# Causal heads: two PSUM banks for the side products and two for the maxima, instead of one and three

## The diff under test

The maxima alternate between banks 4 and 5 and wait for the block two before; the side events alternate between banks 3 and 6 and wait for the side event two before. The order of events is the same.

```diff
-RING, SIDE, OUT = (4, 5, 6), 3, 7
+RING, SIDE, OUT = (4, 5), (3, 6), 7
...
-    ring_bank = lambda x: core.psum[RING[sch.turn[x] % len(RING)] if x[0] == "M" else SIDE]
+    ring_bank = lambda x: core.psum[(RING if x[0] == "M" else SIDE)[sch.turn[x] % 2]]
...
                 if x[0] == "M":
                     if t >= len(RING):
                         pe.wait_ge(s["m_read"], t + 1 - len(RING))
-                elif t >= 1:
-                    old = sch.side[t - 1]
+                elif t >= len(SIDE):
+                    old = sch.side[t - len(SIDE)]
                     pe.wait_ge(released[old[0]], sch.rank[old])
                 return ring_bank(x)
```

## The computation

```python
sx = einsum('bsh,ndh->bnsd', x, hl_w) + hl_b
q = einsum('bnsd,neod->bneso', sx, wq); k = einsum('bnsd,nod->bnso', sx, wk); v = einsum('bnsd,nod->bnso', sx, wv)
scores = einsum('bnesd,bntd->bnest', q, k) * d ** 0.5 + causal
att = softmax(scores, axis=-1)
qkv = einsum('bnest,bntd->bnesd', att, v)
gs = softmax(einsum('bnsf,nef->bnse', out, gate_w) + gate_b, axis=-1)
mixed = einsum('bnsed,bnse->bnsd', ..., gs)
hn = layernorm(mixed + resid, ln_g, ln_b)
...
```

## Where the time went without the edit

| what | value |
|---|---|
| time, median of 3 runs | 5067.87 us (5054.1 to 5068.64) |
| the profiled execution's own time | 5068.65 us |
| its span in the profile | 5066.9 us |
| mean granted TensorE clock | 0.95 |
| PE busy | 4407.2 us, 87% |
| DVE busy | 3414.5 us, 67% |
| ACT busy | 2907.1 us, 57% |
| maxima, line 2100, DVE | 2304 blocks, 1376.5 us, mean 641 ns |
| exponentials, line 1900, ACT | 2304 blocks, 1136.5 us, mean 563 ns |

### One profiled run, no edit

One profiled execution on the slowest core, in us unless ns is written; L12 is line 12 of the kernel. 1 busy time (PEld: TensorE's weight loads), 2 busy tenths in 40 slices (PEclk: granted clock), 3 DMA queues, 4 the chain that ended last, 5 costly groups with the idle time before them and its releaser, 6 DMA issues. The chain is left out here.

```text
span 5066.9 us, 81939 instructions
## 1 busy us (share of the span) xinstructions
PE 4407.2 (87%) x29008; PEld 2568.5 (51%) x29008; DVE 3414.5 (67%) x5380; ACT 2907.1 (57%) x4561; POOL 1137.2 (22%) x1938
## 2 busy tenths in 40 slices
PE   7778879967999999999999999989758878785998
PEld 3666668853333333333333333333358875574665
DVE  8885669965656666656655666656289976886554
ACT  6654467745565566666666665555445654564555
POOL 6100000013322112232133221444300000003555
PEclk9998999988999999999999999999879998897999
DMA  2660124410000000000000000000034410491000
GB/s 92 244 241 0 55 95 166 166 54 1 1 1 1 1 1 1 1 1 1 1 1 1 1 1 1 1 1 1 1 150 166 166 63 0 189 331 44 0 0 17
DMA packets 33685, 285.75 MB, mean 56 GB/s; under 512 B 5989, under 2 KB 14069, under 8 KB 16810
## 3 DMA queue, kind: packets, MB, share of 16 engines
q1 hardware_dynamic: 33450, 282.82, 15.2%
HBM read 280.71 MB, written 2.10 MB: 56 GB/s over the span
## 5 line engine op out<-in xcount | busy, mean ns | idle before, releaser
L2100 DVE TENSOR_REDUCE l1f_pm<-banks 128x1 f32<-128x512 f32 (+3 forms) x2304 | 1376.5, 641 | 764.3 <-PE banks L1758 459.5
L1900 ACT ACTIVATE l1f_PT<-banks 128x512 f32<-128x512 f32 (+3 forms) x2304 | 1136.5, 563 | 829.9 <-PE banks L1784 621.8
L1800 PE MATMUL banks<-l1f_PT,l1f_V 128*64 128x512 f32 (+3 forms) x4608 | 1052.5, 578 | 0.0
L1758 PE MATMUL banks<-l1f_kT,l1f_qT 96*128 96x512 f16 (+3 forms) x2304 | 776.2, 368 | 19.0 <-DVE l1f_pm L2100 14.9
L1784 PE MATMUL banks<-l1f_qT,l1f_kT 99*128 99x512 f16 (+3 forms) x2304 | 690.7, 366 | 20.9 <-ACT l1f_PT L1900 18.9
L1800 PEld LDWEIGHTS banks<-l1f_PT,l1f_V 128*64 128x64 f32 x4608 | 283.0, 137 | 507.4 <-issue 257.1
L1758 PEld LDWEIGHTS banks<-l1f_kT,l1f_qT 96*128 96x128 f16 x2304 | 224.8, 99 | 474.1 <-DVE l1f_pm L2100 211.7
L1784 PEld LDWEIGHTS banks<-l1f_qT,l1f_kT 99*128 99x128 f16 x2304 | 216.2, 98 | 257.0 <-ACT l1f_PT L1900 139.4
L1342 PE MATMUL banks<-l2g_R,l2a_PT 128*128 128x129 f32 x2048 | 257.9, 279 | 31.4 <-ACT l2a_PT L1273 27.7
L1342 PEld LDWEIGHTS banks<-l2g_R,l2a_PT 128*128 128x128 f32 x2048 | 241.0, 193 | 44.8 <-ACT l2a_PT L1273 38.4
L1342 PE MATMUL banks<-l1g_R,l1a_PT 128*128 128x129 f32 x2048 | 252.3, 276 | 11.1 <-PE banks L1327 9.0
(11 more groups left out here) (449 smaller groups left out, 7906.8 us busy)
## 6 DMA issues: line engine op xcount, KB each, us to landing
l0a_tiles<-adjT_dram SPq DMA_DIRECT2D x32, 2048.0 KB, 8.1
l1a_tiles<-adj_dram SPq DMA_DIRECT2D x32, 2048.0 KB, 8.0
l2a_tiles<-adj_dram SPq DMA_DIRECT2D x32, 2048.0 KB, 8.0
l3a_tiles<-adjT_dram SPq DMA_DIRECT2D x32, 2048.0 KB, 8.2
l3f_w<-L_ffn_w_dram SPq DMA_DIRECT2D x2, 1364.0 KB
out_dram<-x_nat SPq DMA_DIRECT2D x1, 2048.0 KB, 8.7
l2f_w<-L_ffn_expert_w_dram SPq DMA_DIRECT2D x3, 384.0 KB, 5.4
l0f_w<-L_ffn_W_dram SPq DMA_DIRECT2D x1, 1024.0 KB, 5.6
```

The costliest lines, as they stand in the source:

```text
L1758: last = nc.tensor.matmul(bank[:, 0:width], h.qT[0:STACK, u // QS % QBUFS, e, r * P:(r + 1) * P], h.kT[0:STACK, n % 2, c * GW:c * GW + wid ...
L1800: last = nc.tensor.matmul(core.psum[OUT][ee * VW:(ee + 1) * VW, lo:GW], h.V[:, n % 2, j, :], h.PT[:, k % SLOTS, ee, lo:GW], start=(j == 0) ...
L1900: nc.scalar.activation(h.PT[:, k % SLOTS, ee, lo:GW], core.psum[b % SCORE_BANKS][:, lo:GW], ACT.Exp, scale=ROOT).then_inc(s["exped"], 1)
L2100: nc.vector.tensor_reduce(h.pm[:, r, c:c + 1], ring_bank(x)[:, 0:width], AX.X, ALU.max).then_inc(s["m_read"], 1)
```

## On the chip

Run time went up by 2.6%.

The kernel takes 5196.12 us (median of 4 runs, 5195.89 to 5206.07) against 5067.45 us before: 129 us more, a ratio of 1.0264 with a 95% interval of 1.0248 to 1.0279. The forecast was 5220 us, 5130 to 5310.

The account below looks back on a forecast made before the run. TensorE's in-order queue was taken as the bound. The sum 5068 + 115 + 120 - 70 = 5233 us was lowered to a forecast of 5220 us for overlapping stalls, range 5130 to 5310; slower by over 0.3% had chance 0.89.

Parts of the forecast that it names:

- TensorE is the bound there, so a stall is paid in full: Where the change acts, TensorE's in-order queue was taken as the bound: busy 480 of 500 us, VectorE 311, clock 0.99.
- The second score block in a row waits out the rest of VectorE's read of the one two before: With two banks, 0.25 us left per period after 0.05 hidden; 576 periods, four in five with full blocks: +115 us.
- Where VectorE first does the output turned back, a gate or a closing maximum, the third block waits longer: Third score block behind VectorE's other work: 1.3 us net for 64 O, 0.4 us for about 100 smaller: +120 us.
- The side products' waits were 80 us and 70 of them would be saved: TensorE's waits on readers of the side bank sum to about 80 us over the stage; 70 us taken as saved.
- The two kinds of stall overlap a little: Stalls of the two kinds overlap, so the forecast was put at 5220 us instead of the sum, 5233 us.
- The rival, all 80 us saved and only 40 lost, 5030 us: Small stalls absorbed by less waiting for ScalarE, burst after O only moves waits: about 5030 us; faster by over 0.3%: 0.07.

## Afterwards

### Why the prediction was right, but for one term of its sum

Main cause of the outcome: with two PSUM banks instead of three for the score blocks whose row maxima VectorE takes, TensorE's in-order queue stands still until VectorE has read the block two before. Taking the third bank away alone cost 231 us (5301 against 5070). Giving the bank to the side products (projections, turned maxima, gates) as a second one saved 105 us of that (5196). The net of the change is +129 us (5196 against 5067; the kernel before ran at 5067 and at 5070 us on the two occasions). Of the 231 us, 27 are not waiting: with a single bank for the side products left beside the two, the granted clock fell more often, and multiplications with V ran at the lower level; 26 of the 105 us are these same 27 given back.

- **TensorE is the bound there, so a stall is paid in full.** Right. Between 2000 and 2500 us it was busy 480 of 500 us before, and 467 after with 4.5% fewer matmuls in the same time (2378 against 2489), at a granted clock of 1.00 and 0.99. With VectorE's reads cut from 642 to 279 ns and three banks, the kernel became only 34 us faster (5036 against 5070): VectorE was not a second bound.
- **The second score block in a row waits out the rest of VectorE's read of the one two before, 0.25 us a period, 115 us in all.** Right. One period took 0.25 us longer in the timeline, and the 584 such places cost 130 us, against which TensorE waited 20 us less for ScalarE: 110 us net. That the length of the read is the cause was shown by cutting it: with reads of a quarter, these places cost 13 us, and the whole change turned from +129 to -39 us (4997 against 5036).
- **Where VectorE first does the output turned back, a gate or a closing maximum, the third block waits longer, 120 us in all.** Right in mechanism and sum, with luck in the parts. For the 64 turned-back outputs 83 us were set, and 78 measured, at 61 places. For the smaller ones 40 us were set, 0.4 us at each of about 100; measured were 45 us at 161 places, 0.28 us at each (gates and values 16 us, closing maxima 29). Of these 45 some 18 lie at second blocks in a row and are in the 130 as well. VectorE's work for the tail of the layer, for which the sum had no term, cost another 25 us the same way, 14 of them within the 130. With VectorE reading one block before it takes the turned-back output, and nothing else moved, 55 us came back (5141 against 5196).
- **The side products' waits were 80 us and 70 of them would be saved.** This is the step that failed, by its size: with the start of each matmul set against its twin in the other kernel, 121 us went ahead of the side products. The loss had been forecast at 222 us net of all else and measured 231 when taken alone; the saving had been forecast at 70 and measured 105 with two banks for the score blocks in both kernels: 110 us ahead of the side products and 26 from the clock, less 34 at the score blocks. That is why the time came 24 us below the forecast of 5220. The 80 us were read from PE's waits between 1300 and 3650 us. First, the stage starts near 1130 us, and 22 of the 121 us stood before 1300. PE's waits of the kernel before, 1100 to 1300 us:

```profile
PE banks L1740 <- ACT l1f_rest L1885: 10.3, 10, 1.3
...
PE banks L1746 <- ACT l1f_rest L1885: 2.6, 2, 1.3
PE banks L1740 <- DVE l1f_at L2116: 2.4, 3, 1.0
```

Secondly, between 1300 and 3650 us the rows of the side products sum to 88 us and the matmuls moved by 99. A 512-column fp16 matmul is shown 0.38 us long while the next can start 0.22 us after it, so 0.16 us of a stall behind such a matmul is shown as busy, and there were 96 such stalls. Thirdly, no reason was given for taking 70 of the 80; nearly all of it went.

The weight loads' view errs the other way. For the kernel before, 1300 to 3650 us:

```profile
PEld banks L1740 <- DVE l1f_at L2116: 35.5, 25, 1.7
...
PEld banks L1769 <- ACT l1f_rest L1885: 23.1, 16, 1.9
...
PEld banks L1746 <- ACT l1f_rest L1885: 17.2, 14, 1.3
```

With the view's smaller rows of the same lines, the projections of the queries (1740) come to 47 us, the turned maxima (1769) to 45, the values (1746) to 20, and the matmuls in this stretch moved by 34, 41 and 13. For the score blocks it errs most: it puts 517 us to them after the change against 190 before, while the matmuls moved by about 245 in the stretch, since a load may wait while an earlier matmul still runs. The Trainium skill, "TensorE: Matmul & The Clock Gate", section "Architectural detail: the array is 16× 32×32, not 1× 128×128", says that TensorE's queue can pull weight loads ahead of matmuls in flight. The trace agrees: in the period at 2460.84 us of the changed kernel the load of a score block starts at 2461.29 and its matmul at 2461.51, while the matmul before it is shown running from 2461.29 to 2461.67.

- **The two kinds of stall overlap a little (13 us taken off).** Right in kind. With a second side bank the stalls of score blocks behind turned-back outputs are 32 us larger than with one, at 36 places where the side product just ahead, which waited for the same VectorE work, now goes 39 us earlier in sum. What the overlap is worth in all is open: no run gave the side products a second bank and left three to the maxima.
- **The rival, all 80 us saved and only 40 lost, 5030 us.** Nothing of the loss was absorbed by ScalarE's slack beyond 20 us at the transposed scores.

### What to carry to other kernels

A ring of buffers between an in-order producer and its reader should be judged by the bursts, how fast the producer hands out blocks and what else the reader does meanwhile, not by mean rates: VectorE was busy 311 of 500 us, and one buffer less still cost 231 us. When a buffer has to move from one ring to another, compare the places: a small wait at 584 places outweighed larger ones at some hundred. Before giving a buffer away, look where the reader's other work stands: put behind one more read, under a stretch in which the producer needs no buffer (here the 1.94 us of a multiplication with V), it all but stopped costing at 55 of 61 places, and 55 us came back without any memory. When waits are summed from a trace, take the whole stage: here 22 of 121 us stood in its first 170 us.

### What the runs showed of the hardware

The small stalls, 0.25 us in each period of 3.7 us, did not lower TensorE's granted clock: between 1500 and 3500 us it was 0.98 to 0.99 before and 0.99 to 1.00 after (its 2.4 GHz level), and the mean over the span was 0.950 and 0.953. With two banks for the maxima and one for the side products, where waits of both kinds were left, it fell to the lower level (1.2 GHz) 36 times in the stage instead of 16, the mean over the span was 0.945, and the multiplications with V took 27 us more; eight of their matmuls took 3.63 us in such a place instead of 1.94. A maximum over 512 columns straight from PSUM was 0.69 us long and one over 128 columns 0.28 us (means of 1920 and of 128 blocks in the kernel before), so a quarter of the columns costs two fifths of the time.
